# A third rotation buffer for the second keys, decoder products moved ahead of the first maximum, and one issuer for all stacks

**Trace summary.** One profiled execution on the slowest core, in us unless ns is written; L12 is line 12 of the kernel. 1 busy time (PEld: TensorE's weight loads), 2 busy tenths in 40 slices (PEclk: granted clock), 3 DMA queues, 4 the chain that ended last, 5 costly groups with the idle time before them and its releaser, 6 DMA issues.

```text
span 219.4 us, 4218 instructions; the slowest of 8 cores (217.0 to 219.4 us)
## 1 busy us (share of the span) xinstructions
PE 197.1 (90%) x1557; PEld 131.1 (60%) x1557; DVE 143.3 (65%) x325; ACT 121.5 (55%) x261; POOL 63.5 (29%) x76
## 2 busy tenths in 40 slices
PE   7889786799997898998999999899998999999990
PEld 2657354277543444554588655477857656999870
DVE  3586894757769668878862998975574450357355
ACT  2135371488888979656564655847447488203110
POOL 2081757784668664511000000100000110011003
PEclk9999998579999999997999999999999999999998
DMA  5934578300167342166000000000000001000102
GB/s 122 269 114 150 123 176 202 96 1 1 47 169 193 101 119 73 54 181 108 4 3 0 0 3 3 0 4 1 0 4 1 3 12 39 0 0 4 48 0 96
DMA packets 16344, 13.86 MB, mean 63 GB/s; under 512 B 3666, under 2 KB 14867, under 8 KB 16259
## 3 DMA queue, kind: packets, MB, share of 16 engines
q1 hardware_dynamic: 16132, 13.14, 22.6%
q0 software_dynamic: 192, 0.46, 0.7%
HBM read 6.12 MB, written 1.05 MB: 33 GB/s over the span
## 4 chain that ended last, share of the span: by engine, by line
PE 60%; DVE 14%; ACT 8%; POOL 7%; issue 5%; DMA 4%; SPq 1%; DVEq 0%; ACTq 0%; POOLq 0%
PE work L1058 23%; PE ps_o L1058 13%; PE ps_s L1058 11%; PE ps_m L1058 9%; DVE mx L804 5%; DMA oT<-wkT 4%; ACT pr L572 3%; ACT turning L565 2%; ACT parts L565 1%; DVE x L881 1%; POOL turning L514 1%; POOL turning L516 1%; POOL turning L513 1%; POOL xt L488 1%; PE work L1176 1%
## 5 line engine op out<-in xcount | busy, mean ns | idle before, releaser
L804 DVE TENSOR_REDUCE mx<-ps_m 128x1 f32<-128x512 f32 x128 | 84.9, 686 | 34.7 <-PE ps_m L1058 33.5
L572 ACT ACTIVATE pr<-ps_s 128x512 f32<-128x512 f32 x128 | 74.6, 599 | 39.7 <-PE ps_s L1058 38.5
L1058 PE MATMUL ps_m<-ks,qs 96*128 96x512 bf16 x128 | 51.6, 405 | 6.4 <-DVE mx L804 3.4
L1058 PE MATMUL ps_s<-qs,ks 98*128 98x256 bf16 x256 | 50.8, 283 | 3.7 <-ACT pr L572 3.3
L525 POOL TENSOR_TENSOR rstd<-ve,mhalf 128x1 f32<-128x1 f32 x16 | 8.5, 548 | 113.5 <-DVE ve L876 113.5
L1058 PEld LDWEIGHTS ps_s<-qs,ks 98*128 98x128 bf16 x256 | 18.2, 100 | 24.7 <-ACT pr L572 12.1
L1058 PE MATMUL work<-xt,wqkv 128*128 128x512 f32 (+1 forms) x60 | 29.0, 560 | 2.3 <-ACT xt L565 0.8
L1058 PE MATMUL ps_o<-pr,vs 128*17 128x256 f32 x512 | 30.7, 380 | 0.0
L1058 PEld LDWEIGHTS ps_m<-ks,qs 96*128 96x128 bf16 x128 | 12.9, 101 | 17.6 <-DVE mx L804 12.4
L1058 PEld LDWEIGHTS ps_o<-pr,vs 128*17 128x17 f32 x512 | 13.4, 97 | 14.3 <-issue 4.7
L565 ACT ACTIVATE parts<-turning 128x512 bf16<-128x512 f32 (+1 forms) x20 | 10.8, 544 | 18.7 <-POOL turning L516 11.8
(11 more groups left out here) (132 smaller groups left out, 244.7 us busy)
## 6 DMA issues: line engine op xcount, KB each, us to landing
ks<-parts SPq DMA_DIRECT2D x22, 128.0 KB, 2.4
qs<-parts SPq DMA_DIRECT2D x12, 128.0 KB, 2.4
qs<-parts SPq DMA_DIRECT2D x21, 64.0 KB, 2.0
xraw<-xT SPq DMA_DIRECT2D x4, 256.0 KB, 4.1
x<-x SPq DMA_DIRECT2D x1, 1024.0 KB, 7.3
out<-x SPq DMA_DIRECT2D x4, 256.0 KB, 2.2
turning<-wup SPq DMA_DIRECT2D x1, 520.0 KB
x<-decT SPq DMA_DIRECT2D x1, 512.0 KB, 8.5
```

The source lines that it names most:

```text
L572: nc.scalar.activation(pr[:, i % PR_RING, k % 2, 2 * (k // 2):2 * (k // 2) + 2, :], ps_s[:, k % 2, :, :], ACT.Exp, scale=float(HD) ** -0.5 ...
L804: nc.vector.tensor_reduce(mx[:, h // HC, k % 2, h % HC:h % HC + 1], ps_m[:, k % 2, :], AX_X, ALU.max).then_inc(mx_st, 1)
L1058: return nc.tensor.matmul(dst, lhsT, rhs, start=first, stop=last, skip_group_check=True)
```

**Timings so far.**

- time, median of 3 runs: 221.41 us (221.35 to 221.56)
- the profiled execution's own time: 221.22 us
- its span, slowest of 8 cores (217.0 to 219.4): 219.4 us
- PE busy: 197.1 us (90%)
- DVE busy: 143.3 us (65%)
- ACT busy: 121.5 us (55%)
- POOL busy: 63.5 us (29%)
- DMA, all queues: 13.86 MB, mean 63 GB/s
- chain that ended last, by engine: PE 60%; DVE 14%; ACT 8%; POOL 7%; issue 5%; DMA 4%

**Computes.**

```python
# attention, x: (16, 512, 256)
q, k, v = [(x @ w.T).reshape(b, s, H, HD) for w in (w_q, w_k, w_v)]
q, k = _apply_rope(q, cos, sin), _apply_rope(k, cos, sin)
att = jax.nn.softmax(jnp.einsum('bqhd,bkhd->bhqk', q, k) / jnp.sqrt(HD), axis=-1)
x = _layernorm(x + jnp.einsum('bhqk,bkhd->bqhd', att, v).reshape(b, s, H * HD) @ w_o.T)
# adapters, N = 8
base = jnp.einsum('btd,de->bte', x, W_base) + b_base
h = jax.nn.relu(jnp.einsum('btd,ndh->nbth', x, W_enc) + b_enc[:, None, None, :])
recon = jnp.einsum('nbth,nhd->nbtd', h, W_dec) + b_dec[:, None, None, :]
adp = connected_idx[jnp.argmin(jnp.mean((recon - x[None]) ** 2, axis=(2, 3)), axis=0)]
mid = jax.nn.relu(jnp.einsum('btd,bdr->btr', x, W_down[adp]) + b_down[adp][:, None, :])
out = _layernorm(x + base + jnp.einsum('btr,brd->btd', mid, W_up[adp]) + b_up[adp][:, None, :])
```

**Modification.**

- The second keys (projection 3) are rotated and split in a buffer of their own, cut from the third probability buffer; the exponential that first writes there waits for their stacks. Their read-out by ScalarE stands before and between the part copies of projections 1 and 2.
- The Gram and the bias product are whole steps before unit 0 instead of pieces in units 12 to 16; ScalarE reads them ahead of unit 0, between the high and the middle part of projection 3.
- SyncE issues all 18 stack DMAs of projections 0 to 2; GpSimd issued 5 of them.
- Of the matmuls on zeros, the 9 at the start stay, the 12 before unit 0 go, and one stands in each of the units 9 to 21. The zeros come from another tile.

```diff
-    (0, QUERY, 1, 0, HALF, 0, HALF), (0, KEY, 1, 0, S, 1, 0),
+    (0, QUERY, 1, 0, HALF, 0, HALF), (0, KEY, 1, 0, S, 2, 0),
...
-BEFORE = {3: (1,), 4: (0,), 5: (2,), 6: (3,), 7: (4, 5), 8: (6,), 9: (7,)}
+BEFORE = {4: (0,), 5: (2,), 6: (1,), 7: (4, 5), 8: (6,), 9: (7,)}
...
-ROWS, POOL_ROWS = range(len(KPARTS)), {0: (0, 2, 4), 1: (3, 5)}
-QK_AT = (-6, -5, -4, -3, 0, 3, 22, 34, 42, 53)
-V_AT = ((-1, -2), (25, 26))
-GRAM_AT = 12
-GRAM_READ, CONSTS_AT = 18, 44
+QK_AT = (-8, -7, -6, -5, 0, 3, 22, 34, 42, 53)
+V_AT = ((-3, -4), (25, 26))
+GRAM_AT = -2
+CONSTS_AT = 44
...
-PROLOGUE_WARM = (9, 12)
+PROLOGUE_WARM, WARM_AT = 9, range(9, 22)
...
-STARTS |= {("gram",): GRAM_AT, ("wb",): GRAM_AT + BLOCKS}
+STARTS |= {("gram",): GRAM_AT, ("wb",): GRAM_AT + 1}
...
+        spare = pr[:, PR_RING - 1]
+        ropes = (turning[:, 0, 0], turning[:, 0, 1], spare[:, 0, 0:2, :].rearrange("p a s -> p (a s)"))
+        rems = (turning[:, 1, 0], turning[:, 1, 1], spare[:, 0, 2:4, :].rearrange("p a s -> p (a s)"))
+        thirds = (parts[:, 0], parts[:, 1], spare[:, 1, :, :].rearrange("p a s -> p (a s)").bitcast(
+            BF16).rearrange("p (k s) -> p k s", s=S)[:, 0:len(PART), :])
...
             low(wv[:, LO], wv_raw, wv[:, HI], wvlo_st)
-            stack(pool, 1, POOL_ROWS[1], pool_stack_in)
             pool.wait_ge(trig_in, 16 * 2)
             rotate(POOL_ROPE[0])
...
                 act.wait_ge(s_mm, UNITS * i + k + 1)
+                if i == PR_RING - 1 and k == 0:
+                    stacked(act, POOL_ROPE[0])
...
             high_weight(0)
+            store_qk(3, 0)
             high_part(1)
+            store_qk(3, 1)
+            store_qk(3, 2)
             middle_part(1)
             high_part(2)
-            for piece in range(3):
-                store_qk(3, piece)
             middle_part(2)
             for j in (1, 0):
                 store_v(0, j)
             high_part(3)
+            store_gram()
+            store_wb()
             middle_part(3)
...
-                if u == GRAM_READ:
-                    store_gram()
-                    store_wb()
...
             for u in range(FIRST, END):
-                if u == 0:
-                    keep_warm(PROLOGUE_WARM[1], unused, zeros[:, 0:P], zeros[:, 0:S])
+                if u in WARM_AT:
+                    keep_warm(1, unused, zeros[:, 0:P], zeros[:, 0:S])
```

More of the change, by code:

```diff
@@ L100 @@
 NORM = (48, 84)
-PIECES = {"qk": 6, "v": 6, "gram": BLOCKS, "encode": 4, "score": 5, "loss": 2, "finish": 2}
+PIECES = {"qk": 6, "v": 6, "encode": 4, "score": 5, "loss": 2, "finish": 2}
 WEIGHTS_LOW_AT = (16, 24, 41, 27)
@@ L156 @@
 FIRST = STARTS[STEPS[0]]
-HELD = {"maxima": 0, "qk": QK_READ + 2, "v": PIECES["v"], "gram": BLOCKS + 1, "wb": 1, "turn_o": 1, "turn_y": 2, "output": 2,
+HELD = {"maxima": 0, "qk": QK_READ + 2, "v": PIECES["v"], "gram": 1, "wb": 1, "turn_o": 1, "turn_y": 2, "output": 2,
         "turn_x": 2, "encode": PIECES["encode"] + 1, "score": PIECES["score"] + 1, "loss": 2, "down": 1}
@@ L218, in build @@
         turning = sb("turning", [P, 2, 2, S])
-        rope, rem = turning[:, 0], turning[:, 1]
         parts = sb("parts", [P, 2, 3, S], BF16)
@@ L286, in build @@
         stack_in = [sem(f"stack_in{m}") for m in range(len(PROJECTIONS))]
-        pool_stack_in = {m: sem(f"pool_stack_in{m}") for m in POOL_ROWS}
         mrow_in = [sem(f"mrow_in{q}") for q in range(QUARTERS)]
@@ L366, in finish_bank, with stack @@
             return bank[:, E * (t % 2):E * (t % 2 + 1)]
-        def stack(eng, m, rows, done):
+        def stack(eng, m):
             b, which, c, _, _, _, _ = PROJECTIONS[m]
@@ L373, in stack @@
             for part, ready, n in (("hi", part_st, 1), ("mid", part_st, 2), ("lo", left_st, 2)):
-                for t in rows:
+                for t in range(len(kind)):
                     if kind[t] == part:
@@ L377, in stack @@
                         eng.dma_start(dst[t:STACK:len(KPARTS), b, HC * c:HC * (c + 1), tokens(m)],
-                                      parts[:, buf, PART[part], cols]).then_inc(done[m], 16)
+                                      thirds[buf][:, PART[part], cols]).then_inc(stack_in[m], 16)
         def stacked(eng, m):
[L382 to L385, removed]
+            eng.wait_ge(stack_in[m], 16 * len(KPARTS))
         def by_chunk(w):
@@ L450, in _ @@
             for m in DVE_ROPE:
-                stack(sp, m, [t for t in ROWS if t not in POOL_ROWS.get(m, ())], stack_in)
+                stack(sp, m)
             for c in range(EC):
@@ L458, in _ @@
                          one[:, :].unsqueeze(1).to_broadcast([MROWS, B * H, S])).then_inc(one_in, 16)
-            stack(sp, POOL_ROPE[0], ROWS, stack_in)
+            stack(sp, POOL_ROPE[0])
             load_raw(sp, 3, encT)
@@ L469, in _ @@
                     if u == at:
-                        stack(sp, m, ROWS, stack_in)
+                        stack(sp, m)
                 if u == ADAPTERS_AT:
@@ L511, in rotate @@
                 buf, cols = place(m)
-                r, z, part = rope[:, buf, cols], rem[:, buf, cols], parts[:, buf, :, cols]
+                r, z, part = ropes[buf][:, cols], rems[buf][:, cols], thirds[buf][:, :, cols]
                 nc.gpsimd.tensor_tensor(r, r, cos[:, tokens(m)], ALU.mult).then_inc(turn_st[m], 1)
@@ L536, in _ @@
                 low(w[:, LO, :, tok(1)], whole[:, :, tok(1)], w[:, HI, :, tok(1)], wqklo_st)
-            stack(pool, 0, POOL_ROWS[0], pool_stack_in)
             pool.wait_ge(whi_st, 1)
             low(wv[:, LO], wv_raw, wv[:, HI], wvlo_st)
-            stack(pool, 1, POOL_ROWS[1], pool_stack_in)
             pool.wait_ge(trig_in, 16 * 2)
@@ L605, in store_qk @@
                     read_out(act, step)
-                    for k in BEFORE[m]:
+                    for k in BEFORE.get(m, ()):
                         act.wait_ge(left_st[k], 2)
-                    copy(rope[:, buf, cols], ps)
+                    copy(ropes[buf][:, cols], ps)
                 elif piece == 1:
-                    copy(rem[0:64, buf, cols], ps[64:P, :], scale=-1.0)
+                    copy(rems[buf][0:64, cols], ps[64:P, :], scale=-1.0)
                 else:
-                    empty(copy(rem[64:P, buf, cols], ps[0:64, :]), step)
+                    empty(copy(rems[buf][64:P, cols], ps[0:64, :]), step)
             def high_part(m):
@@ L618, in high_part @@
                 buf, cols = place(m)
-                copy(parts[:, buf, 0, cols], rope[:, buf, cols]).then_inc(part_st[m], 1)
+                copy(thirds[buf][:, 0, cols], ropes[buf][:, cols]).then_inc(part_st[m], 1)
             def middle_part(m):
@@ L623, in middle_part @@
                 buf, cols = place(m)
-                copy(parts[:, buf, 1, cols], rem[:, buf, cols]).then_inc(part_st[m], 1)
+                copy(thirds[buf][:, 1, cols], rems[buf][:, cols]).then_inc(part_st[m], 1)
             def high_weight(k):
@@ L771, in turn @@
                     read_out(dve, step)
-                    nc.vector.tensor_tensor(rope[:, buf, cols], ps, cos[:, tokens(m)],
+                    nc.vector.tensor_tensor(ropes[buf][:, cols], ps, cos[:, tokens(m)],
                                             ALU.mult).then_inc(turn_st[m], 1)
@@ L775, in turn @@
                     nc.vector.scalar_tensor_tensor(
-                        out=rem[0:64, buf, cols], in0=ps[64:P, :], scalar=-1.0,
+                        out=rems[buf][0:64, cols], in0=ps[64:P, :], scalar=-1.0,
                         in1=trig[64:P, 1, tokens(m)], op0=ALU.mult, op1=ALU.mult).then_inc(turn_st[m], 1)
                 elif piece == 2:
-                    empty(nc.vector.tensor_tensor(rem[64:P, buf, cols], ps[0:64, :],
+                    empty(nc.vector.tensor_tensor(rems[buf][64:P, cols], ps[0:64, :],
                                                   trig[0:64, 1, tokens(m)], ALU.mult), step)
@@ L783, in turn @@
                     was_emptied(dve, step)
-                    nc.vector.tensor_tensor(rope[:, buf, cols], rope[:, buf, cols], rem[:, buf, cols],
+                    nc.vector.tensor_tensor(ropes[buf][:, cols], ropes[buf][:, cols], rems[buf][:, cols],
                                             ALU.add).then_inc(turn_st[m], 1)
@@ L789, in leave @@
                 buf, cols = place(m)
-                nc.vector.tensor_tensor(rem[:, buf, cols], rope[:, buf, cols], parts[:, buf, 0, cols],
+                nc.vector.tensor_tensor(rems[buf][:, cols], ropes[buf][:, cols], thirds[buf][:, 0, cols],
                                         ALU.subtract).then_inc(left_st[m], 1)
@@ L795, in low_part @@
                 buf, cols = place(m)
-                nc.vector.tensor_tensor(parts[:, buf, 2, cols], rem[:, buf, cols], parts[:, buf, 1, cols],
+                nc.vector.tensor_tensor(thirds[buf][:, 2, cols], rems[buf][:, cols], thirds[buf][:, 1, cols],
                                         ALU.subtract).then_inc(left_st[m], 1)
@@ L1177, in turn_maxima, with decoder, decoder_bias @@
```

(19 more changed lines are left out.)

**After the run.** Change in run time: +1.2%.

The changed kernel takes 223.91 us (median of 8 executions, 222.71 to 224.88) against 221.48 us of the kernel before in the same comparison: ratio 1.0116, 95% interval 1.0095 to 1.0138. It is 1.2% slower. Every ratio here leaves out executions in which the cores of one die ran over 1% longer, at a lower clock, than those of the other, or which took over 1.5% more than the fastest of the same kernel. The profiled execution took 224.25 us; its cores span 219.6 to 222.5 us (before: 217.0 to 219.4).

The account below looks back on a forecast made before the run. Up to about 46 us it saw no engine full but a chain through ScalarE and GpSimd ending last, TensorE nearly always busy after. Gains of 0.3 and 0.6 us, about 0.9 us, gave 220.6 us, range 219.4 to 222.6 us.

Parts of the forecast that it names:

- the one on the clock: Half clock from 37 us into the full stretch, 0.81 over 46 to 49 us, should not come: 0.6 us gained.
- 0.6 us of gain: Over 46 to 49 us, at the full stretch's start: clock 1.00 instead of 0.81 over 3 us.
- where they were: High parts of x, at 31.08 us behind the read-outs of projections 4 and 5, held in place by the later unit 0.
- the first maximum 1.2 us later: Ahead of unit 0: 2.76 us of zeros out, about 2.4 us Gram and 2.16 us bias products in; maximum was at 23.7 us.
- its strongest rival: TensorE stands still 3 to 4 us before the first exponential, clock falls: costs 1.5 to 2.5 us, 222.3 us; slower 0.33.
- the second keys' stacks land about 1 us earlier: Ahead of the seventeenth maximum: rotation about 3 us earlier on GpSimd, stacks about 1 us earlier, TensorE's 2.00 us wait gone.
- stands behind ScalarE's copy of wbase: First exponential, at 46.17 us, follows this copy, which waited for GpSimd, so little of the maxima's 2 to 4 us lead lasts.
- the 0.3 us that were booked for it: Chain to the first exponential: the Gram read-out between two part copies goes, 0.3 us of gain.

**Why the prediction was wrong.**

It said 220.6 us, 0.9 us faster, and the kernel became 1.2% slower, 223.91 us. The main cause is the bias products ahead of the first maximum: with them alone moved to unit 17, and 6 matmuls on zeros ahead of unit 0 instead, the kernel took 220.07 us, 0.6% faster than the kernel before (ratio 0.9940), where with them ahead of unit 0 it is 1.2% slower (1.0116). With Gram and bias products both put back it took 220.05 us. So the early Gram products, the third buffer, SyncE's stacks and the spread zeros did no harm together: with all four in, and only the bias products elsewhere, the kernel is faster than before.

The step that failed is the one on the clock. The prediction said of the half-clock stretch around 37 to 47 us that "this fall should not come" once the gap ahead of it was closed and zeros stood in units 9 to 21, and booked 0.6 us of gain. What came instead are two other falls: one at the bias products, and one in a standstill of 4.1 to 5.1 us before the first exponential, which lasts into the full stretch behind it, where TensorE is always busy: from the first exponential to ScalarE's first read-out of the value sums it took 14.7 to 15.3 us instead of 12.8 to 13.0. The 0.6 us were not there to be had either: with the clock at 1.00 this stretch takes 12.7 or 12.8 us, so the low clock of before cost at most 0.3 us in it.

How these products, 1.9 us of work on matrices of two columns, cost 3.8 us (223.91 less 220.07):

- **The first fall comes with them.** The clock fell to half (1.2 of 2.4 GHz) during these products or just behind them and stayed there for 3 to 7 us: 0.57 to 0.79 on average over 22 to 30 us where it had been 1.00 on seven of eight cores, and where it is 1.00 on all eight with the bias products in unit 17. On the three cores where it fell early the bias products took 2.9 to 3.3 us instead of 1.92, and the first maximum came at 25.4 to 26.7 us, against 24.0 to 24.5 on the other five. Projections 4 and 5 ran slow there, and the high parts of x, GpSimd's chain and the first exponential followed: 48.1 us on the slowest core against 46.2. The prediction said that the later unit 0 holds the high parts of x "where they were"; they came at 33.4 us on the slowest core, 2.3 us later. That step failed too.
- **The start is later in any case.** The prediction put the first maximum 1.2 us later, by 2.4 us of Gram and 2.16 us of bias products in for 2.76 us of zeros out, though these add up to 1.8 us. On the middle core it did come 1.2 us later (24.5 against 23.3), by luck: the products took less (1.95 and 1.92 us at full clock), and a wait was left out. Three PSUM banks go round in the order of the steps, and the bias products' bank is emptied by ScalarE's copy of the values; TensorE stood still 1.7 to 1.9 us for it. On core 5 ScalarE had itself waited 2.45 us, just ahead of that copy, for VectorE, whose subtraction of 128x256 took 1.48 us while GpSimd, now earlier at the second keys, ran; it took 0.42 us before. The subtraction is as long in the two kernels of 220.05 and 220.07 us, where no bias product stands behind it.
- **A second fall lands in the full stretch.** The maxima ran through to 41.0 to 43.7 us, and TensorE stood still until the first exponential, 5.07 us on the slowest core. The clock fell in it and was 0.50 over 49 to 54 us, where TensorE is busy all the time. With 16 matmuls on zeros in the standstill the full stretch took 12.7 or 12.8 us on the seven cores whose clock then stayed. The prediction had this as its strongest rival, at 1.5 to 2.5 us, and gave slower 0.33; its size was about right, but it came on top of the first fall. In units 9 to 21, where zeros were laid, the clock did stay high (no run leaves these zeros out, so that they held it is not shown), but they end where the standstill begins, and with the bias products in unit 17 the clock fell among them, in a wait of 1.9 to 3.7 us or just behind it.

That the maxima ran through is not what the third buffer brought. The prediction had the second keys' stacks land about 1 us earlier, as GpSimd starts their rotation about 3 us earlier. It did (at 17.3 to 18.7 us against 20.8 to 22.2), but the last of these stacks landed at 33.8 to 34.9 us, where it had been 33.1 to 35.0: no earlier. The gap ahead of the seventeenth maximum closed mostly because the maxima before it ran late (the sixteenth done at 34.3 to 37.0 us, before at 32.3 to 34.7). With the bias products in unit 17 the maxima were early again, TensorE waited 1.9 to 3.7 us for these stacks, and the standstill lay there instead of in front of the full stretch.

The Trainium skill, TensorE: Matmul & The Clock Gate, Part 1, says that the array's clock has two states, half speed after idleness and full speed after activity. The late fall agrees: it follows a standstill, and goes away on seven of eight cores when this is filled. The early fall is not told by standing still: with the wait before the bias products filled with zeros, to 0.5 us on core 5 and to nothing on four of the others, the clock still fell on six cores, about 1.3 us behind the bias products on core 5, though the trace shows TensorE as busy in them. With 7 zero matmuls of 512 columns between them as well, it fell on none in the execution that was profiled.

How the loss splits is known only in part. With TensorE fed in all three places the kernel took 222.29 us: ratio 1.0062 to the kernel before instead of 1.0116, so by the times the clock is worth about 0.5%, 1.2 us (each ratio is known to 0.2 or 0.3%). By the longest span of each execution it is worth 2.3 us in the median (219.9 against 222.2), but up to 1.6 us more of these executions' time than usual stood outside the spans, without a visible reason. The rest, up to the 220.07 us with the bias products in unit 17, was not taken apart; the bank, the products ahead of unit 0, the 1.5 us of zeros that this version adds there, and clock falls in executions without a profile may all have a part.

What was right in the prediction: the first exponential stands behind ScalarE's copy of wbase and GpSimd's chain (with the three copies moved behind it, it came at 42.2 to 45.6 instead of 45.4 to 48.1 us). The Gram read-out that left this chain gave the 0.3 us that were booked for it: from the high parts of x to the first exponential it takes 14.7 us instead of 15.1. And the half-clock stretch of before went away. That stretch, though, had cost little. With the bias products in unit 17 it is there again, 0.50 over 36 to 40 us, and that kernel is among the two fastest: it lies where TensorE has time, and it is over before the full stretch.

**What to carry to other kernels.**

Before moving small work forward, look at where the clock is low and whether TensorE has time there: a half-clock stretch that ended before the stretch in which TensorE is always busy was cheap here, and closing it by running ahead can push the standstill, and the fall behind it, up against that stretch. Follow the order of shared banks for every step that is moved, not only for its neighbours, and judge a wait for a DMA by when its last piece lands, not by how early the work ahead of it starts. And do not count thin matmuls that a trace shows as busy as a filling before looking at the granted clock behind them. Zeros in wide matmuls held the clock here, but they are worth laying only where the time is empty on all cores, since one core whose clock falls sets the time and zeros in full time are paid one for one.

**What the hardware showed that was not expected.**

- The clock fell behind 1.9 us of matmuls of 2 columns that the trace shows as busy, with 0.5 us of standstill or none ahead of them; with wide zeros before and between them it stayed at 1.00 on all eight cores of the execution that was profiled. What stands behind them, TensorE busy 0.69 of the time over 26 to 27 us on core 5, was not tested by itself.
- VectorE's subtraction with two inputs in SBUF, 128x256, took 1.48 us beside a GpSimd operation and 0.42 us without one. The Trainium skill, SBUF — State Buffer, SBUF: two separate sides, says that such an operation and a GpSimd operation that reads SBUF lock each other out of a shared pair of ports for a whole instruction. The trace agrees: VectorE's 20.40 to 21.88 us overlaps GpSimd's 19.89 to 21.60 us, and ends just behind it. In the kernel before, where GpSimd's first rotation began at 21.89 us on the same core, the same line reads 19.76 us and 0.42.
- The cores differ much in one execution although they run the same program: with zeros in the late standstill their spans were 217.0 to 222.1 us, and the longest was the one core whose clock fell in the full stretch; with the clock at 1.00 over 22 to 54 us on all of them, 217.5 to 218.7 us.
